# A two-layer metaformer kernel: the per-head ends of each chunk turned on DVE instead of multiplied on PE, and the last half-batches of the second experts scaled on DVE

## The chip, the cores and the metric

The kernel runs on one core of one Trainium2 chip. The metric is device time in microseconds (us) from start to end of one execution; lower is better. PE is the matrix engine, DVE the vector engine, ACT the scalar engine, POOL the GpSimd engine, SP the engine that issues DMAs.

## The reference

The input is four batches of 1024 tokens with 256 channels. Two layers follow each other, each a mixer and then a pair of experts:

```python
x = x + _L0_conv_ref(_ln_c(x), ...)        # mixer 0: gated linear attention (mLSTM), 8 heads of 64
t = t + _L0_ffn_ref(_ln_t(t), ...)         # experts 0: best 2 of 8 per batch, 256 -> 512 -> 256, then layer norm
x = x + _L1_conv_ref(_ln_c(x), ...)        # mixer 1: softmax(nf adj nf^T) over 1024 tokens
t = t + _L1_ffn_ref(_ln_t(t), ...)         # experts 1
```

Two pieces matter here. In mixer 0 each head has a running maximum over the tokens, for which gates are summed along time:

```python
lf = jax.nn.log_sigmoid(fg)
lc = jnp.cumsum(lf, axis=-1)
M = lc[..., :, None] - lc[..., None, :]
logD = jnp.where(mask, M + ig[..., None, :], -jnp.inf)
m = jnp.max(logD, axis=-1, keepdims=True)
```

The experts end with

```python
out = _layer_norm(out + x, gamma, beta)    # (x - mu) * rsqrt(var + eps) * gamma + beta
```

whose result is added to the tokens.

## The kernel before

**Mixer 0.** The tokens are cut into eight half-batches u = 0 to 7 of 512 tokens, and each into four chunks of 128. Every engine has its own program, a list of steps written out by hand, and the engines meet only through semaphores. In the body of the loop for u stand the attention steps of half-batch u (`scores`, `log_weights`, `attend` on PE; `weigh`, `take` on DVE; `exp_weights` on ACT) and, between them, the preparation of the half-batches after it. The gates of half-batch u + 1 lie with 32 rows, one for each chunk and head (row = 8 * chunk + head), on 128 columns, one for each token of a chunk. On DVE `gate_sums` makes the running sums (`row_n`) and the running maximum inside the chunk (`row_m`, L1276). Then each head needs the ends of its own four chunks in one row. Before, that is done with a product. DVE writes the 32 ends spread over four columns each (`ends`, L1278), PE multiplies them with a matrix that says which rows share a head (`heads`, L401, which writes a PSUM bank), and DVE reads the bank (`gate_max`, L1290), runs a scan over the four chunks (L1292), and corrects `row_m` with what came in (L1300, semaphore `m_ready`). Behind `m_ready` come, in turn, ACT `max_high` (L806), DVE `max_rest` (L1304), ACT `max_middle` (L810), DVE `max_low` (L1309, `parts_ready`); POOL has `exp_args` (L1054, L1055) and behind it `decayed_queries` (L1066) and `low_keys` (L1061). The next DVE steps are `take` (L1325, L1330), `weigh` (L1317) and `low_x` (L1233), and for `low_x` waits PE's next large step, `values` (L87 with m_wvx), then `up` of half-batch u + 2, whose first result ACT starts (L778) and DVE finishes (`taps`, L1245, L1249, L1250). In the last such loop body (u = 6) there is no half-batch u + 2, so `values` waits for nothing of `low_x`, and PE goes on to `columns` (L445), which waits for ACT's `exp_rows` (L814 to L817).

**The ring of PSUM banks.** `up`, `keys`, `heads`, `values`, `turn_x`, `turn` and others take their result's bank from a ring of four. `claim` lets PE wait until the bank's user of four claims earlier has been read:

```python
r = len(TAKEN)
if r >= NG:
    pe.wait_ge(*freed(*TAKEN[r - NG]))
```

The claims of a loop body with even u from 2 on, around the place, are: `key_tokens` (read by DVE's `scaled_keys`, L1339), `down` (read by DVE's `add`, L1385), `keys`, `keys`, `heads`, `turn_x`, `turn_x`, `turn`, `turn`, `values`. With odd u the first of these is `decays`, not `key_tokens`; with u = 0 there is no `down`.

**Second experts (`experts` with layer = 1).** The eight half-batches h = 0 to 7 run as a pipeline. For each h PE makes the hidden layer (`first`) and, one half-batch behind, the four token tiles of the output (`second`). DVE adds them to the bias part, and takes mean and variance (`sum_rows`, `sum_stats`, L2176 to L2187). POOL takes the root (`roots`, L2009, L2011), ACT scales (`normalise`, L1966), and POOL multiplies by gamma, adds beta and adds to X (`tail`, L2018, L2021, L2024: twelve passes of 128x256). The last half-batch (h = 7) goes another way: for each tile DVE takes the statistics (L2279, L2281), subtracts the mean and multiplies by gamma in one pass (L2282), POOL takes the root (L2068), DVE scales and adds beta in one pass (L2264, `last_tail`), POOL adds to X (L2072, L2075). SP stores half-batches 0 to 6 as 512 KB each and the last four tiles as 128 KB each, in order, each when `z_done` says that X is complete.

## Time and profile before

| what | before |
|---|---|
| median of 3 runs | 1235.06 us (1234.82 to 1236.27) |
| the profiled execution, its own time | 1241.41 us |
| its span in the trace | 1239.6 us |
| busy: PE, DVE, ACT, POOL | 1106.5, 917.1, 756.5, 664.3 us |
| mixer 0 | from the start to about 582 us |
| second experts | from about 1035 us to the end |
| `second`, one tile of 128x256 | 24 products (L87 to L89), 0.109 us from start to start |
| the last 512 KB store | issued at 1229.63, its data move from about 1230.5 |
| the last 128 KB store | issued at 1237.0, landed 1.7 us later |
| the running sum on 32x128 (L1271), DVE | 0.41 us |

The profiled execution is 6.4 us longer than the median; its trace is used for where time lies, and differences worked out from it are taken off the median. An engine's busy time says nothing on whether it is waited for; that is read from the waits and the order of starts. In the timelines a row gives start, duration, engine, line, operation, output and input tiles, and in brackets the idle time ahead of it with what ended it.

### The profile page before, as it was taken

How to read it: one execution, taken by the hardware profiler on the slowest of the kernel's cores; microseconds unless marked ns; L12 is line 12 of the kernel's file. 1: busy time of each engine (PE TensorE's matmuls, PEld its weight loads, DVE VectorE, ACT ScalarE, POOL GpSimd, SP SyncE). 2: the span in 40 equal slices, each digit the busy share in tenths (PEclk: the TensorE clock that was granted, in tenths of full speed). 3: DMA queues.
4: the chain of work that ended last, by engine and by line, in shares of the span. 5: the costliest groups of instructions: out<-in, count | busy, mean ns of one | idle time of the engine just before them, and what ended most of it. 6: DMA issues, size and time to landing. Idle time of an engine off the chain costs nothing.

```text
span 1239.6 us, 24532 instructions
## 1 busy us (share of the span) xinstructions
PE 1106.5 (89%) x8868; PEld 795.7 (64%) x8868; DVE 917.1 (74%) x2232; ACT 756.5 (61%) x1488; POOL 664.3 (54%) x742
## 2 busy tenths in 40 slices
PE   5798988898889988988899999999989989899996
PEld 4566766666666766767466667666656566566664
DVE  5768878796868887775776755788888885766654
ACT  5675766677576767652766656464747553776661
POOL 2125645656445646675144655665656663166465
PEclk9998989898999999898999989999999999999998
DMA  9000000000000000000520100062525242123001
GB/s 296 1 2 1 2 2 1 1 2 1 2 2 1 2 2 1 2 1 9 171 77 26 65 2 1 16 115 46 98 38 101 57 88 94 61 77 129 17 19 51
DMA packets 98344, 52.05 MB, mean 42 GB/s; under 512 B 70884, under 2 KB 93544, under 8 KB 98000
## 3 DMA queue, kind: packets, MB, share of 16 engines
q1 hardware_dynamic: 97808, 49.89, 15.9%
q8 instruction: 71, 1.16, 0.4%
q10 hardware_dynamic: 416, 0.59, 0.1%
q14 instruction: 49, 0.40, 0.1%
HBM read 29.50 MB, written 4.19 MB: 27 GB/s over the span
## 4 chain that ended last, share of the span: by engine, by line
issue 16%; POOL 12%; PE 10%; POOLq 7%; DVE 4%; ACT 1%; DVEq 1%
PE ps L87 3%; PE ps L89 3%; PE ps L88 3%; POOL y L2035 2%; POOLq L2609 2%; POOLq L2616 2%; POOL m_y L2617 2%; POOL y L2021 1%; POOL X L2024 1%; POOL y L2018 1%; ACT y L1966 1%; POOL u L2049 1%; POOLq L2010 1%; DVE m_mn L2721 1%; POOLq L2634 1%
## 5 line engine op out<-in xcount | busy, mean ns | idle before, releaser
L87 PE MATMUL ps<-w,hp 128*128 128x256 f16 x768 | 210.2, 274 | 11.1 <-ACT m_y L2544 3.9
L88 PE MATMUL ps<-w,hp 128*128 128x256 f16 x768 | 210.1, 274 | 0.0
L89 PE MATMUL ps<-w,hp 128*128 128x256 f16 x768 | 210.1, 274 | 0.0
L2169 DVE TENSOR_TENSOR hp<-ps,hp 128x512 f16<-128x512 f32 x128 | 87.9, 688 | 76.8 <-ACT ps L1959 76.5
L1958 ACT ACTIVATE hp<-ps,b 128x512 f16<-128x512 f32 x128 | 89.1, 696 | 58.5 <-PE ps L89 56.7
L830 ACT ACTIVATE m_dbuf<-m_lw,m_cols 128x128 f32<-128x128 f32 x256 | 73.0, 375 | 53.9 <-PE m_lw L483 53.6
L87 PE MATMUL ps<-uf,w 128*128 128x512 f16 x256 | 98.1, 383 | 5.8 <-DVE uf L2144 3.1
L88 PE MATMUL ps<-uf,w 128*128 128x512 f16 x256 | 98.0, 383 | 0.0
L89 PE MATMUL ps<-uf,w 128*128 128x512 f16 x256 | 98.0, 383 | 0.0
L87 PEld LDWEIGHTS ps<-w,hp 128*128 128x128 f16 x768 | 75.4, 98 | 31.8 <-issue 7.9
L88 PEld LDWEIGHTS ps<-w,hp 128*128 128x128 f16 x768 | 75.4, 98 | 17.4 <-issue 0.3
L1959 ACT ACTIVATE ps<-ps,b 128x512 f32<-128x512 f32 x128 | 85.4, 667 | 0.0
L2009 POOL TENSOR_TENSOR yrstd<-yvar,consts 128x4 f32<-128x4 f32 x14 | 14.3, 1019 | 128.7 <-DVE yvar L2187 128.7
L89 PEld LDWEIGHTS ps<-w,hp 128*128 128x128 f16 x768 | 75.4, 98 | 9.0
L1066 POOL TENSOR_TENSOR m_xs<-m_xa,m_xs 128x512 f32<-128x512 f32 x28 | 36.0, 1286 | 83.4 <-ACT m_xs L839 82.0
L503 PE MATMUL m_av<-m_vext,m_pbuf 128*128 128x65 f32 x512 | 76.1, 277 | 1.3 <-DVE m_num L1325 1.2
L503 PEld LDWEIGHTS m_av<-m_vext,m_pbuf 128*128 128x128 f32 x512 | 73.1, 207 | 4.3 <-DVE m_num L1325 2.7
L2035 POOL TENSOR_TENSOR y<-u,b 128x256 f32<-128x256 f32 x64 | 48.4, 789 | 50.6 <-DVE b L2163 48.4
L1250 DVE SCALAR_TENSOR_TENSOR m_xa<-m_g,m_pc,m_xa 128x509 f32<-128x509 f32 (+2 forms) x96 | 71.4, 744 | 2.4
L87 PE MATMUL m_g<-m_xn,m_wup 128*128 128x512 f16 x128 | 50.6, 395 | 18.4 <-DVE m_xa L1250 13.8
L1077 POOL TENSOR_TENSOR m_vroot<-m_vsum,consts 128x16 f32<-128x16 f32 x15 | 43.4, 2895 | 33.2 <-DVE m_vsum L1364 33.2
L2531 ACT ACTIVATE hp<-ps,m_mn 128x1024 f16<-128x1024 f32 x32 | 35.5, 1111 | 41.4 <-DVE m_mn L2721 41.3
(409 smaller groups left out, 3510.7 us busy)
## 6 DMA issues: line engine op xcount, KB each, us to landing
s<-in_e_w SPq DMA_DIRECT2D x30, 512.0 KB, 4.1
out<-X SPq DMA_DIRECT2D x7, 512.0 KB, 2.9
X<-in_x SPq DMA_DIRECT2D x3, 1024.0 KB, 11.3
sb<-in_e_b SPq DMA_DIRECT2D x16, 128.0 KB, 6.2
X<-in_x SPq DMA_DIRECT2D x2, 512.0 KB, 7.5
m_sz<-in_blocks SPq DMA_DIRECT2D x1, 1024.0 KB, 8.2
s<-in_e_w SPq DMA_DIRECT2D x8, 128.0 KB, 2.3
m_sel<-in_sel SPq DMA_DIRECT2D x1, 768.0 KB
```

What stands on the lines that cost most here:

```text
L87: pe.matmul(out, a[0], b[0], start=start, stop=False)
L88: pe.matmul(out, a[0], b[1], start=False, stop=False)
L89: return pe.matmul(out, a[1], b[0], start=False, stop=stop)
L503: t = pe.matmul(num_part(h), pbuf[hf][:, slot * P:(slot + 1) * P], vext[k % 2][:, h * VW:(h + 1) * VW], start=not has_carry(k), stop=par = ...
L830: t = act.activation(dbuf[g % 2][:, t0], lw[:, t0], ACT.Exp, bias=col(k, 2, slot_head(4 * hf + s)))
L1066: pool.tensor_tensor(xs[k % 2][:, :, :], xa[k // TU % 3][:, :, chunk_cols(k)], xs[k % 2][:, :, :], ALU.mult).then_inc(xs_ready, 1)
L1077: pool.tensor_tensor(vroot[:, :], vsum[:, :], K["neg_half"][:, 0:1].broadcast_to([P, 2 * NH]), ALU.pow)
L1250: t = dve.scalar_tensor_tensor(out=x[:, m, s:HALF], in0=src[:, 0:HALF - s], scalar=pc[:, m, j:j + 1], in1=x[:, m, s:HALF], op0=ALU.mult, o ...
L1958: act.activation(hp[:, h % 2, 0, j, :], bank(i)[:, :], ACT.Gelu, bias=b1[:, h // 2 % 2, s, f:f + 1])
L1959: act.activation(bank(i)[:, :], bank(i)[:, :], ACT.Gelu, bias=b1[:, h // 2 % 2, s, f:f + 1]).then_inc(g_ready, 1)
L2035: pool.tensor_tensor(y[:, h % 2, n, :], u[:, h % 2, n, :], b2[:, h // 2 % 2, :], ALU.add).then_inc(ub_ready, 1)
L2169: dve.tensor_tensor(hp[:, h % 2, 1, j, :], bank(i)[:, :], hp[:, h % 2, 0, j, :], ALU.subtract).then_inc(h_lo, 1)
```

## The change

In mixer 0 the step `heads` goes away on PE, with its bank, its two semaphores and DVE's copy of the result. DVE writes the ends spread over 32 columns (a head's own column group) where it wrote 4, turns both 32x32 blocks with one transpose, and sums each chunk's eight columns. `gate_max` is no step of its own any more: its work stands right behind `gate_sums`, so ahead of `add` and `scaled_keys`, which it followed before. The eight filling products of the start stand ahead of `log_weights(0)` where they stood ahead of `heads(0)`.

In the second experts half-batch 6 goes the way of half-batch 7: DVE centres its four tiles and multiplies by gamma, and later, one tile at a time between the tiles of half-batch 7, scales and adds beta; POOL only adds to X. ACT's `normalise(6)` and POOL's `tail(6)` are gone. Half-batch 7 signals by semaphores of its own (`zl_ready`, `zl_done`), and the very last addition to X is done by DVE.

```diff
@@ mixer0, tensor
-            def heads(u):
-
-                o = claim("heads", u)
-                pe.wait_ge(ends_ready, u + 1)
-                pe.matmul(o[0:64, 0:2 * TU], head_sel[R, TU:TU + 64], ends[R, :], start=True,
-                          stop=True).then_inc(ring_full, 1)
...
-            keep_busy(pe, av[:, 0:P], K["ident"], FILL_GATES)
-            heads(0)
             values(0)
             up(1, 0)
+            keep_busy(pe, av[:, 0:P], K["ident"], FILL_PARTS)
             log_weights(0)
...
                     keys(2 * u + 2, 1)
-                    heads(u + 1)
                 if on:
                     attend(g + 5)
@@ mixer0, vector
-                dve.tensor_scalar(ends[R, TU:], head_sel[R, 0:TU], row_n[R, P - 1:P], -1.0, ALU.mult, ALU.mult)
+                dve.tensor_scalar(ends[R, NR:], head_sel[R, TU:], row_n[R, P - 1:P], -1.0, ALU.mult, ALU.mult)
...
-                dve.tensor_scalar(ends[R, 0:TU], head_sel[R, 0:TU], row_m[R, P - 1:P], None,
-                                  ALU.mult).then_inc(ends_ready, 1)
+                dve.tensor_scalar(ends[R, 0:NR], head_sel[R, TU:], row_m[R, P - 1:P], None, ALU.mult)
...
-            def gate_max(u):
-
-                dve.wait_ge(ring_full, full("heads", u))
-                dve.tensor_copy(tops[R, :], bank("heads", u)[R, 0:2 * TU]).then_inc(heads_read, 1)
+                dve.drain()
+                dve.transpose(turned[R, :], ends[R, :])
+                dve.drain()
+                dve.tensor_reduce(tops[R, :], turned[R, :].rearrange("p (c h) -> p c h", h=NH), AX_X, ALU.add)
                 dve.drain()
                 dve.tensor_tensor_scan(dm[R, 1:TU + 1], tops[R, 0:TU], tops[R, TU:], dm[R, 0:1], ALU.max, ALU.add)
...
                 if nxt:
-                    gate_max(u + 1)
                     max_rest(u + 1)
@@ experts, gpsimd
         roots(LAST - 1)
-        tail(LAST - 1)
...
+        if out is None:
+            tail(LAST - 1)
...
+        else:
+            for n in range(TH):
+                last_root(n)
+                finish(LAST - 1, n, (z_ready, tile(LAST - 1, n + 1)), z_done)
+                if n >= 1:
+                    finish(LAST, n - 1, (zl_ready, n), zl_done)
@@ experts, vector
+        if out is not None:
+            dve.wait_ge(small_in, 32)
+            for n in range(TH):
+                centred(LAST - 1, n)
         for n in range(TH):
...
+            centred(LAST, n)
+            if out is not None:
+                if n == 0:
+                    dve.wait_ge(y_rstd, LAST)
+                scaled(LAST - 1, n, z_ready)
             if n >= 1:
                 last_tail(n - 1)
         dve.drain()
         last_tail(TH - 1)
+        if out is not None:
+            dve.drain()
+            dve.wait_ge(zl_done, TH - 1)
+            t = tile(LAST, TH - 1)
+            dve.tensor_tensor(X[:, t, :], X[:, t, :], y[:, 1, TH - 1, :], ALU.add).then_inc(zl_done, 1)
```

`finish(h, n, ready, done)` waits for `ready` and adds tile n of half-batch h to X; `centred` is the pass with mean and gamma, `scaled` that with the root and beta.

What the diff does to DVE's order in the loop body of u = 2 (gates of half-batch 3). Before:

```order
L1278 TENSOR_SCALAR m_ends<-m_head_sel,m_row_m 32x4
L1283 COPY m_dm<-m_dm 32x1
L1385 TENSOR_TENSOR X<-X,m_g 128x512
L1339 TENSOR_TENSOR m_ktw<-m_g,m_cols 128x512
L1290 COPY m_tops<-m_g 32x8
L1292 SCALAR_TENSOR_TENSOR m_dm<-m_tops,m_dm 32x4
```

The same place in the changed kernel:

```order
L1267 TENSOR_SCALAR m_ends<-m_head_sel,m_row_m 32x32
L1271 COPY m_dm<-m_dm 32x1
L1276 STREAM_TRANSPOSE m_turned<-m_ends 32x64
L1278 TENSOR_REDUCE m_tops<-m_turned 32x8
L1280 SCALAR_TENSOR_TENSOR m_dm<-m_tops,m_dm 32x4
L1282 TENSOR_TENSOR m_own<-m_dm,m_head_sel 32x4
L1283 TENSOR_TENSOR m_peak<-m_dm,m_tops 32x4
L1285 TENSOR_REDUCE m_start<-m_own 32x1
L1286 TENSOR_TENSOR m_dm<-m_dm,m_peak 32x4
L1288 TENSOR_SCALAR m_row_m<-m_row_m,m_start 32x128
L1373 TENSOR_TENSOR X<-X,m_g 128x512
L1327 TENSOR_TENSOR m_ktw<-m_g,m_cols 128x512
```

The copy out of PSUM has become a transpose and a reduction, and `add` (X) and `scaled_keys` (m_ktw) have moved from ahead of the scan to behind the last step of the chain.

DVE's end of the program, from the statistics of half-batch 6 to the second tile of half-batch 7, before:

```order
L2187 TENSOR_SCALAR yvar<-ymv 128x4
L2176 TENSOR_TENSOR y<-y,ps 128x256
L2179 BN_STATS yst<-y 128x6
L2279 BN_AGGR ymv<-yst 128x2
L2281 TENSOR_SCALAR yvar<-ymv 128x1
L2282 SCALAR_TENSOR_TENSOR y<-y,ymv,gam 128x256
```

and in the changed kernel:

```order
L2188 TENSOR_SCALAR yvar<-ymv 128x4
L2261 SCALAR_TENSOR_TENSOR y<-y,ymv,gam 128x256 x4
L2177 TENSOR_TENSOR y<-y,ps 128x256
L2180 BN_STATS yst<-y 128x6
L2291 BN_AGGR ymv<-yst 128x2
L2293 TENSOR_SCALAR yvar<-ymv 128x1
L2261 SCALAR_TENSOR_TENSOR y<-y,ymv,gam 128x256
L2265 SCALAR_TENSOR_TENSOR y<-y,yrstd,bet 128x256
```

Four centring passes for half-batch 6 stand ahead of the first tile of half-batch 7, and one scaling pass of half-batch 6 behind each tile's own.

## Rows read from the trace of the kernel before

**Rows 1.** Waits, mixer 0: who waited, for whom, total us, times, longest.
```profile
PE m_g L401 <- DVE m_ends L1278: 10.2, 5, 3.0
PE m_g L401 <- DVE m_ktw L1339: 6.2, 3, 2.4
```

**Rows 2.** Timeline, DVE, loop body u = 2: gates of half-batch 3.
```profile
228.70 2.13 DVE L1276 TENSOR_TENSOR_SCAN m_row_m<-m_row_i 32x128 f32<-32x128 f32 x1
230.91 0.22 DVE L1278 TENSOR_SCALAR m_ends<-m_head_sel,m_row_m 32x4 f32<-32x4 f32 x1
...
231.20 0.69 DVE L1385 TENSOR_TENSOR X<-X,m_g 128x512 f32<-128x512 f32 x1
231.80 0.68 DVE L1339 TENSOR_TENSOR m_ktw<-m_g,m_cols 128x512 f32<-128x512 f32 x1
...
233.21 0.22 DVE L1292 TENSOR_TENSOR_SCAN m_dm<-m_tops,m_dm 32x4 f32<-32x4 f32 x1
...
234.11 0.28 DVE L1300 TENSOR_SCALAR m_row_m<-m_row_m,m_start 32x128 f32<-32x128 f32 x1
234.76 0.39 DVE L1304 TENSOR_TENSOR m_row_r<-m_row_m,m_part 32x128 f32<-32x128 f32 x1 [0.38 <-ACT m_part L806]
236.21 0.79 DVE L1309 TENSOR_TENSOR m_part<-m_row_r,m_part 32x128 bf16<-32x128 f32 x1 [1.06 <-ACT m_part L810]
```

**Rows 3.** Timeline, POOL, the same stretch.
```profile
228.66 1.90 POOL L1079 TENSOR_TENSOR m_sq<-m_num,m_vroot 128x1024 f32<-128x1024 f32 x1
...
235.56 1.29 POOL L1066 TENSOR_TENSOR m_xs<-m_xa,m_xs 128x512 f32<-128x512 f32 x1 [0.16 <-issue]
236.81 2.34 POOL L1061 TENSOR_TENSOR m_kf<-m_kf,m_kf 128x512 f16<-128x512 f32 x2
```

**Rows 4.** Timeline, PE, the same stretch: the head product and the next values.
```profile
232.54 0.38 PE L401 MATMUL m_g<-m_ends,m_head_sel 32*64 32x8 f32 x2 [1.88 <-DVE m_ktw L1339]
...
240.29 0.39 PE L87 MATMUL m_g<-m_wvx,m_xn 128*128 128x512 f16 x1 [0.79 <-DVE m_xn L1233]
```

**Rows 5.** Timeline, DVE, loop body u = 1: gates of half-batch 2.
```profile
163.49 0.22 DVE L1278 TENSOR_SCALAR m_ends<-m_head_sel,m_row_m 32x4 f32<-32x4 f32 x1
...
164.72 0.22 DVE L1292 TENSOR_TENSOR_SCAN m_dm<-m_tops,m_dm 32x4 f32<-32x4 f32 x1
```

**Rows 6.** Timeline, PE, loop body u = 6: columns of half-batch 7.
```profile
508.28 0.24 PE L445 MATMUL m_g<-ident,m_row_r 32*128 32x32 f32 x1
```
**Rows 7.** Timeline, ACT, loop body u = 6: the last of exp_rows.
```profile
505.71 0.19 ACT L817 ACTIVATE m_dm<-m_dm 32x4 f32<-32x4 f32 x1
```

**Rows 8.** Timeline, DVE: first wait for taps, loop bodies u = 2 and u = 3.
```profile
243.90 0.16 DVE L1249 COPY m_halo<-m_g 128x3 f32<-128x3 f32 x1 [1.51 <-ACT m_xa L778]
...
311.31 0.22 DVE L1245 SCALAR_TENSOR_TENSOR m_xa<-m_halo,m_pc,m_xa 128x3 f32<-128x3 f32 x1 [3.19 <-ACT m_xa L778]
```

**Rows 9.** Stretches in loop body u = 3: busy us of PE, PEld, DVE, ACT, POOL, granted clock, DMA.
```profile
303.00:306.00 3.00, 1.16 (x9) 0.86 (x8) 2.72 (x8) 2.67 (x8) 2.84 (x3) 1.00 0.00 0
306.00:310.00 4.00, 3.98 (x11) 1.52 (x12) 2.12 (x5) 0.60 (x1) 3.84 (x4) 0.57 0.00 0
```

**Rows 10.** Timeline, DVE, the end of the program.
```profile
1230.35 0.49 DVE L2264 SCALAR_TENSOR_TENSOR y<-y,yrstd,bet 128x256 f32<-128x256 f32 x1 [6.29 <-POOL yrstd L2068]
...
1232.88 0.41 DVE L2176 TENSOR_TENSOR y<-y,ps 128x256 f32<-128x256 f32 x1
...
1234.21 0.48 DVE L2282 SCALAR_TENSOR_TENSOR y<-y,ymv,gam 128x256 f32<-128x256 f32 x1
1234.61 1.56 DVE L2264 SCALAR_TENSOR_TENSOR y<-y,yrstd,bet 128x256 f32<-128x256 f32 x2
```

**Rows 11.** Timeline, POOL, the end of the program.
```profile
1236.25 0.72 POOL L2075 TENSOR_TENSOR X<-X,y 128x256 f32<-128x256 f32 x1 [0.36 <-DVE y L2264]
```

**Rows 12.** Stretches of 1 us at the end, columns as in rows 9.
```profile
1227.00:1228.00 1.00, 0.34 (x4) 0.06 (x1) 0.00 (x0) 0.00 (x0) 1.00 (x2) 1.00 0.00 0
...
1231.00:1232.00 1.00, 0.00 (x0) 0.00 (x0) 0.78 (x3) 0.00 (x0) 0.64 (x1) 0.71 1.02 347
```

More of the change, by code:

```diff
@@ L49 @@
 GROW = 96
-FILL_GATES, FILL_PARTS = 8, 0
+FILL_PARTS = 8
 PC_TAP, PC_CB, PC_NW, PC_SKIP = 0, TAPS, TAPS + 1, TAPS + 2
@@ L143, in mixer0 @@
         gb = sb("gb", [64, 1])
-        head_sel = sb("head_sel", [64, TU + 64])
+        head_sel = sb("head_sel", [64, TU + NR])
         sel = sb("sel", [GROW, NR, P], BF16)
@@ L169, in mixer0 @@
         row_r, row_l, row_n, row_i, row_m = (sb("row_" + n, [GROW, P]) for n in "rlnim")
-        dm, ends, tops = sb("dm", [64, ND]), sb("ends", [64, 2 * TU]), sb("tops", [64, 2 * TU])
+        dm, ends, turned = sb("dm", [64, ND]), sb("ends", [64, 2 * NR]), sb("turned", [64, 2 * NR])
+        tops = sb("tops", [64, 2 * TU])
         own, start, peak = sb("own", [64, TU]), sb("start", [64, 1]), sb("peak", [64, TU])
@@ L202, in mixer0 @@
             "gk_hi", "gk_lo", "ga_hi", "ga_lo", "gvx_hi", "gvx_lo", "wvx_hi", "wvx_lo"))
-        gate_n, ends_ready, heads_read = sem("gate_n"), sem("ends"), sem("heads_read")
+        gate_n = sem("gate_n")
         init_done, consts_hi = sem("init_done"), sem("consts_hi")
@@ L250, in freed @@
                 return gate_in, at[0] + 1
-            if kind == "heads":
-                return heads_read, at[0] + 1
             if kind == "kf":
@@ L1509, in _ @@
             gate_sums(0)
-            gate_max(0)
             max_rest(0)
@@ L1749, in experts @@
      uf_lo, h_full, g_ready, h_lo, b2_ready, ub_ready, y_full, y_read, y_stats, y_rstd, z_ready, z_done,
-     x_out, v_var, v_root, u_first, *w1_q) = (sem(L + n) for n in names)
+     x_out, v_var, v_root, u_first, zl_ready, zl_done, *w1_q) = (sem(L + n) for n in names)
     w1_in, w2_in = (w1_in0, w1_in1), (w2_in0, w2_in1)
@@ L1816, in store @@
         def store(t, count):
-            sp.wait_ge(z_done, t + count)
+            if t < LAST * TH:
+                sp.wait_ge(z_done, t + count)
+            else:
+                sp.wait_ge(zl_done, t - LAST * TH + count)
             sp.dma_start(out[t * P:(t + count) * P, :].rearrange("(n p) c -> p n c", p=P),
@@ L1996, in scalar @@
             front.high_nf(0, 1)
-        normalise(LAST - 1)
+        if out is None:
+            normalise(LAST - 1)
         if front is not None:
@@ L2063, in gpsimd, with last_root @@
                 v_root_of(5)
-        roots(LAST - 1)
-        tail(LAST - 1)
-        for n in range(TH):
+        def last_root(n):
             pool.wait_ge(y_stats, LAST + n + 1)
@@ L2069, in gpsimd, with finish @@
                                ALU.pow).then_inc(y_rstd, 1)
-            if n >= 1:
-                pool.wait_ge(z_ready, tile(LAST, n))
-                pool.tensor_tensor(X[:, tile(LAST, n - 1), :], X[:, tile(LAST, n - 1), :], y[:, 1, n - 1, :],
-                                   ALU.add).then_inc(z_done, 1)
-        pool.wait_ge(z_ready, tile(LAST, TH))
-        pool.tensor_tensor(X[:, tile(LAST, TH - 1), :], X[:, tile(LAST, TH - 1), :], y[:, 1, TH - 1, :],
-                           ALU.add).then_inc(z_done, 1)
+        def finish(h, n, ready, done):
+            pool.wait_ge(*ready)
+            pool.tensor_tensor(X[:, tile(h, n), :], X[:, tile(h, n), :], y[:, h % 2, n, :], ALU.add).then_inc(done, 1)
+        roots(LAST - 1)
+        if out is None:
+            tail(LAST - 1)
+            for n in range(TH):
+                last_root(n)
+                if n >= 1:
+                    finish(LAST, n - 1, (z_ready, tile(LAST, n)), z_done)
+            finish(LAST, TH - 1, (z_ready, tile(LAST, TH)), z_done)
+        else:
+            for n in range(TH):
+                last_root(n)
+                finish(LAST - 1, n, (z_ready, tile(LAST - 1, n + 1)), z_done)
+                if n >= 1:
+                    finish(LAST, n - 1, (zl_ready, n), zl_done)
     def vector(dve, front=None):
@@ L2257, in vector, with centred, scaled @@
                 front.low_weights()
+        def centred(h, n):
+            dve.scalar_tensor_tensor(out=y[:, h % 2, n, :], in0=y[:, h % 2, n, :], scalar=ymv[:, h % 2, n, 0:1],
+                                     in1=gam[:, :], op0=ALU.subtract, op1=ALU.mult)
+        def scaled(h, n, ready):
+            dve.scalar_tensor_tensor(out=y[:, h % 2, n, :], in0=y[:, h % 2, n, :], scalar=yrstd[:, h % 2, n:n + 1],
+                                     in1=bet[:, :], op0=ALU.mult, op1=ALU.add).then_inc(ready, 1)
         def last_tail(n):
@@ L2263, in last_tail @@
                 dve.wait_ge(small_in, 32)
-            dve.scalar_tensor_tensor(out=y[:, 1, n, :], in0=y[:, 1, n, :], scalar=yrstd[:, 1, n:n + 1],
-                                     in1=bet[:, :], op0=ALU.mult, op1=ALU.add).then_inc(z_ready, 1)
+            scaled(LAST, n, z_ready if out is None else zl_ready)
+        if out is not None:
+            dve.wait_ge(small_in, 32)
+            for n in range(TH):
+                centred(LAST - 1, n)
         for n in range(TH):
@@ L2901, in arrange @@
         a[name] = c(bits.astype(np.uint16)).view(np.uint32)
-    head_sel = np.zeros((TU * NH, TU + 64), f)
+    head_sel = np.zeros((TU * NH, TU + TU * NH), f)
     head_sel[rows, rows // NH] = 1
-    head_sel[:, TU + 32:] = rows[:, None] % NH == rows[None, :] % NH
+    head_sel[:, TU:] = rows[:, None] % NH == rows[None, :] % NH
     a["head_sel"] = head_sel
```

5 lines of the change are left out of this document (1 added, 4 removed).

## The prediction

> **What bounds the kernel now.** I read the waits of mixer 0 first. PE stood 10.2 us before the head products for DVE's `ends`, five times, and 6.2 us, three times, for the bank that `scaled_keys` frees [rows 1]. That is 16.4 us, but it is the price only if PE is what the half-batch waits for, so I next followed one loop body in DVE's timeline. For the gates of half-batch 3 DVE runs from `ends` at 230.91 to `max_low` at 236.21 [rows 2], then `take`, `weigh` and `low_x`, and PE's `values` starts at 240.29 after a wait for `low_x` [rows 4]. So between 232.9 and 240.3 the path is DVE's chain of small steps (with ACT in its middle), not PE: PE's stand before the head product at 232.54 is followed by another at 240.29. What the change is worth per half-batch is what DVE's chain gets shorter, not what PE waited.
>
> At the end of the program DVE stands 6.29 us before L2264, for a root of POOL [rows 10]; POOL was busy with its twelve passes for half-batch 6. PE's last product ends about 1227.34 [rows 12], while the last addition to X starts at 1236.25 and ends at 1236.97 [rows 11]: this end is bound by POOL.
>
> **Mixer 0, the chain per half-batch.** Removed: PE's product and DVE's copy. Added: a transpose of 32x64 and a reduction over 32x64, each behind a drain. No row shows this transpose. Its nearest rows are small passes on 32 rows: 0.22 for 32x4, 0.28 for 32x128 [rows 2]. I take 0.25 for the transpose and 0.22 for the reduction, 0.07 each for the drain (the gaps seen between dependent small passes); from below it could be 0.1 less, from above, if the transpose went at twice the time of a 32x128 pass (0.56), 0.3 more. From the start of `ends` to the scan that makes 0.14 for the memset or copy between, then 0.07 + 0.25 + 0.07 + 0.22 + 0.07, with the rest of the first drain about 0.95 us. The wider `ends` pass (32 columns, not 4) costs some 0.03 and is in it.
>
> Before, the same stretch was 230.91 to 233.21 = 2.30 us for half-batch 3, where `add` and `scaled_keys` stand in it and PE answers late, and 163.49 to 164.72 = 1.23 us for half-batch 2 [rows 2, 5]. So the scan comes 1.35 us earlier in the first kind (half-batches 3 and 5; 7 is told below) and 0.28 us in the second (1, 2, 4, 6). Half-batch 0, at the start, has 0.9 on both sides: nothing.
>
> `add` and `scaled_keys` (0.60 each from start to start [rows 2]) now stand behind L1300. In the second kind only one of them is there, and DVE waited 0.38 for ACT anyway, so `max_rest` stays early enough: ACT's `max_middle` stands behind `read_keys` and sets the pace. Gain 0.28 each, 1.1 in four. In the first kind both are there: `max_rest` starts 0.24 + 1.2 = 1.44 us behind L1300, not 0.65. POOL's L1066 starts 235.56 - 234.11 = 1.45 us behind L1300 [rows 2, 3]. These two collide: at 228.66 POOL's L1079 (1.90 us) started 0.04 before DVE's scan, and the scan took 2.13 us [rows 2, 3], where the running sum of that shape takes 0.41. If DVE is first the gain is the full 1.35; if POOL is first, `max_rest` ends some 1.3 later and the gain is about 0.1. I take the middle, 0.7, twice: 1.4 (0.2 to 2.7).
>
> Half-batch 7 has no `low_x` ahead of `values`. Its `columns` start at 508.28, though `exp_rows` was done at 505.71 + 0.19 = 505.90 [rows 6, 7]: 2.4 us of PE being late, which began with the head product behind `scaled_keys`. With `attend`, `scores` done in that wait, PE is not late. I take 2.4 (1.3 if PE runs it at half clock, 3.7 if `exp_rows` comes earlier too).
>
> Chain in mixer 0: 1.1 + 1.4 + 2.4 = 4.9 us less (2.6 to 7.5).
>
> **What the freed PE time triggers.** `attend` and `scores`, which PE did right ahead of `turn_x`, now run while DVE is in its chain, and PE then stands in front of `turn_x`, of `turn`, and most of all of `values`. In loop body u = 3 the trace shows what such a stand can cost: PE was busy 1.16 of 3.00 us up to 306, then the granted clock was 0.57 from 306 to 310 (1.2 GHz most of the time) [rows 9], `values` and `up` ran in it, and DVE waited 3.19 us for the first `conv` result instead of 1.51 [rows 8]: 1.68 us lost on the path. Of the six half-batches with `up` behind `values` this is the only one now. With PE's work moved ahead of the stand I expect it in three, so two more: +3.4 us. The bounds are none (-1.7) and all six (+8.4).
>
> **The start.** The eight fillers move behind `values(0)` and `up(1, 0)`, still ahead of the wait for `parts_ready`. Nothing: they fill the wait that was there, as they take about 2 us of it.
>
> **The end of the program.** POOL loses twelve passes and gets four additions. DVE gets four centring passes, four scaling passes and one addition. A pass costs 1234.61 - 1234.21 = 0.40 us, and from the tile's sum to its own centring pass it is 1234.21 - 1232.88 = 1.33 us [rows 10]. A tile of half-batch 7 on DVE is thus 1.33 + 3 x 0.40 = 2.53 us, just under the 24 x 0.109 = 2.6 us that PE needs for one; the four first passes (1.6 us) fill DVE's wait for PE and the 6.29 us that go away. So DVE is with PE when the last tile is complete: sum at 1227.5, statistics 1228.8, centring 1228.8 to 1229.2, scaling of (6,3) to 1229.65, of (7,2) to 1230.05, of (7,3) to 1230.5. POOL adds (6,3) and (7,2) at 0.69 to 0.72 each [rows 11], and DVE adds (7,3) behind them, at 1231.3 to 1231.7 if nothing collides. The scan above was held by a POOL pass for the whole of it, so the last passes of the two engines may take turns: from 1228.8 four passes of DVE (1.6), two of POOL (1.4), DVE's addition (0.4) and some waits make 1232.4. I take that, 0.7 later than without collisions: X is complete at 1232.4, not 1236.97. That is 4.6 us.
>
> The Trainium skill, "SBUF — State Buffer", section "Who interferes with whom", says that a DVE instruction with two SBUF inputs and a GpSimd one that reads SBUF exclude each other, and that whichever issues first holds the port for its whole length. All eight passes that the change gives to DVE are of that kind, so the rule speaks against the change; by it the end costs the 0.7 that I took, without it the sum below would be 6.0 us in place of 5.3. The trace agrees with it at L1276, 2.13 us.
>
> But SP stores in order, and the 512 KB of half-batch 6 now go with the last tiles: 1 MB from about 1231.8 (the store is issued at 1230.85, and data move about 0.95 later), at 347 GB/s [rows 12] 3.0 us, done about 1234.9; the span ends 0.9 later, 1235.8. Saved: 1239.6 - 1235.8 = 3.8 us. Bounds: 5.3 without collisions and with stores at no more cost, 2.5 if the collisions double and the stores queue.
>
> **Sum.** -4.9 + 3.4 - 3.8 = -5.3 us against the profiled execution's span of 1239.6 (its own time 1241.41). That execution is 6.4 us over the median; I take the difference off the median of 1235.06: 1229.8 us.
>
> **Rivals.**
> *The clock takes the gain.* If `values` and `up` fall into 1.2 GHz in all six half-batches: -4.9 + 8.4 - 3.8 = -0.3, 1234.8 us. For it speaks that PE then has less to do between `scores` and `values` than in the stretch of [rows 9]; against it that it came only once in six, though PE waited before.
> *The clock stays.* None, and the collisions go DVE's way: -7.5 - 1.7 - 3.8 = -13, at the middle -10.4: 1224.7 us.
> *Slower.* DVE's two steps behind `add` fall under POOL's whole row of passes: L1066 and both of L1061 (1.29 + 2.34 us [rows 3]) ahead of `max_low`, which would end 1.45 + 1.29 + 2.34 = 5.1 us behind L1300, where it ends 2.9 behind it now. That is +2.1 in each of seven: +14.7 - 4.9 - 3.8 = +6.0, 1241.1 us. It decides if POOL gets the port again between its own passes. Against it: `max_low` ran with L1066 in 0.79 us and ended 0.15 after it, not after L1061 [rows 2, 3].
> *The mixer gives nothing,* since each body finds its own next wait, and the end saves 2.5: 1232.6 us.
>
> **How the numbers follow.** Forecast 0.50 (own range 1226.5 to 1233), clock takes the gain 0.16, clock stays 0.18, slower 0.05, mixer nothing 0.11. The range of 8 in 10 is 1223.5 to 1235.2. 0.2% is 2.5 us, about what a measurement of this kernel can tell from none. Faster by more: 0.48 of the forecast, 0.18, half of the last, making 0.72; within: 0.02, 0.14, 0.05, 0.01 of the slower case's near edge, making 0.20; slower: the rest with misjudged prices, 0.08.
>
> **What would show it.** After: no L401 and no DVE wait of 6.29 at the end; the transpose at 0.2 to 0.3 us; from `ends` to the scan about 0.95 us in all half-batches; PE's wait before `values` longer than 0.79; DVE's waits for the first `conv` result at 1.5 or 3.2 us, whose count settles the clock; the end at about 8.5 us behind PE's last product, not 12.3. I am wrong if `max_rest` ends late in more than two half-batches, if the transpose is over 0.6 us, or if the last store lands over 4 us after the last addition.

## The result and the profile after

The changed kernel is slower: 1252.32 us median of 4 runs (1245.29 to 1253.86), against 1235.66 (1234.82 to 1236.46) for the kernel before beside it. The ratio is 1.0108, 95% interval 1.0066 to 1.0149 (the two medians alone give 1.0135). The forecast was 1229.8 us. The profiled execution took 1253.86 us with a span of 1252.1, 12.5 more than the 1239.6 of before.

| place | before | after | difference |
|---|---|---|---|
| mixer 0 done (its first router product) | 582.7 | 596.9 | +14.2 |
| second experts start (the same product) | 1035.4 | 1051.8 | +2.2 in between |
| PE's last product ends | 1227.34 | 1243.02 | -0.7 in the experts |
| from there to the end of the span | 12.26 | 9.08 | -3.2 |

The loss is made in mixer 0, the end gives about what was forecast. The code between the two did not change, and its 2.2 us lie within the spread of that stretch over all the kernels here (451.3 to 457.6 us; before 452.6, after 454.8). I looked for the loss first where the forecast had put a gain, in DVE's chain of small steps. The timeline of DVE after, gates of half-batch 3, answers to [rows 2]:

```profile
234.52 0.23 DVE L1267 TENSOR_SCALAR m_ends<-m_head_sel,m_row_m 32x32 f32<-32x32 f32 x1
234.68 0.14 DVE L1271 COPY m_dm<-m_dm 32x1 f32<-32x1 f32 x1
234.89 0.23 DVE L1276 STREAM_TRANSPOSE m_turned<-m_ends 32x64 f32<-32x64 f32 x1
235.19 0.21 DVE L1278 TENSOR_REDUCE m_tops<-m_turned 32x8 f32<-32x64 f32 x1
235.48 0.22 DVE L1280 TENSOR_TENSOR_SCAN m_dm<-m_tops,m_dm 32x4 f32<-32x4 f32 x1
...
236.39 0.28 DVE L1288 TENSOR_SCALAR m_row_m<-m_row_m,m_start 32x128 f32<-32x128 f32 x1
236.69 0.69 DVE L1373 TENSOR_TENSOR X<-X,m_g 128x512 f32<-128x512 f32 x1
237.30 0.68 DVE L1327 TENSOR_TENSOR m_ktw<-m_g,m_cols 128x512 f32<-128x512 f32 x1
238.01 1.22 DVE L1292 TENSOR_TENSOR m_row_r<-m_row_m,m_part 32x128 f32<-32x128 f32 x1
239.60 0.79 DVE L1297 TENSOR_TENSOR m_part<-m_row_r,m_part 32x128 bf16<-32x128 f32 x1 [0.37 <-ACT m_part L799]
```

The transpose takes 0.23 us and the reduction 0.21, and from `ends` to the scan over the chunks it is 235.48 - 234.52 = 0.96 us, as put down (0.95), where it was 2.30. So the new operations are not dear. One step is late, `max_rest` (L1292 here), which took 1.22 us in half-batches 3 and 5, where it took 0.39 before [rows 2] (`max_low` is L1297 here). POOL's timeline says why; its row answers to the first pass in question of [rows 3], L1066 there and L1055 here:

```profile
237.79 1.29 POOL L1055 TENSOR_TENSOR m_xs<-m_xa,m_xs 128x512 f32<-128x512 f32 x1 [0.16 <-issue]
```

POOL started 0.22 us ahead of DVE, and DVE's pass ends at 239.23, after POOL's 239.08. The Trainium skill, "SBUF — State Buffer", section "Who interferes with whom", says that a DVE instruction with two SBUF inputs and a GpSimd one that reads SBUF contend, that the port pair which they share is an exclusive lock, and that the order of issue decides who blocks the other; the trace agrees, with these 1.22 us. Even so `max_low` ends 240.39 - 234.45 = 5.94 us behind the end of the running maximum (L1265), against 237.00 - 230.83 = 6.17 before. The chain is shorter in every half-batch. The loss must stand behind it, and the timeline of PE shows it (answers to [rows 4]; the products of `attend` and `scores` end ahead of the first row):

```profile
236.16 0.23 PE L89 MATMUL m_sc<-m_xa,m_kf 64*128 64x128 f16 x2
238.03 1.47 PE L356 MATMUL m_g<-ident,m_xn 128*128 128x128 f32 x8 [1.65 <-DVE m_ktw L1327]
...
240.73 1.12 PE L510 MATMUL m_g<-ident,m_sq 128*128 128x128 f32 x4 [0.37 <-ACT m_kf L838]
243.68 0.61 PE L87 MATMUL m_g<-m_wvx,m_xn 128*128 128x512 f16 x1 [1.84 <-DVE m_xn L1222]
...
248.35 0.63 PE L89 MATMUL m_g<-m_xn,m_wup 128*128 128x512 f16 x1
248.91 0.24 PE L437 MATMUL m_g<-ident,m_row_r 32*128 32x32 f32 x1
```

Before, `values` began at 240.29 with 0.39 us for a product [rows 4], and `columns` at 242.99, 2.70 us later. Now each of the twelve products of `values` and `up` takes 0.61 to 0.63, and `columns` comes 5.23 us behind `values`. The stretches of before and then of after (columns as in [rows 9]) show the granted clock beside what PE did ahead of it:

```profile
232.54:236.90 4.36, 4.36 (x34) 4.01 (x34) 2.18 (x9) 2.40 (x6) 2.18 (x4) 0.50 0.00 0
236.90:240.29 3.39, 2.60 (x20) 2.26 (x17) 3.09 (x9) 3.04 (x8) 3.23 (x3) 0.82 0.00 0
240.29:243.00 2.71, 2.71 (x13) 1.11 (x13) 2.11 (x5) 0.60 (x1) 2.41 (x4) 1.00 0.02 6
```

```profile
234.00:238.00 4.00, 2.39 (x35) 2.08 (x32) 3.40 (x13) 1.70 (x5) 1.18 (x4) 1.00 0.00 0
238.00:243.68 5.68, 3.44 (x16) 2.65 (x17) 4.91 (x10) 4.17 (x11) 5.01 (x4) 0.55 0.01 3
243.68:248.91 5.23, 5.23 (x13) 1.65 (x13) 2.11 (x5) 0.60 (x1) 4.18 (x5) 0.51 0.00 0
```

Before, PE's stand came ahead of the head product, the clock was 0.50 (1.2 GHz) right behind it, under `attend` and `scores`, and 1.00 again when `values` began. DVE was the engine waited for in those microseconds, so the slow products cost nothing. After, `attend` and `scores` run at 1.00 ahead of the stands, and PE is then busy only 2.39 of 4.00 and 3.44 of 5.68 us. The low stretch begins in the second of these and lies on all of `values` and `up`, where ACT and DVE wait for PE. The waits say the same. First PE's, then DVE's (who waited for whom, total us, times, longest; they answer to [rows 1] and [rows 8]):

```profile
PE m_g L87 <- DVE m_xn L1222: 11.8, 7, 2.3
PE m_g L356 <- DVE X L1373: 7.5, 3, 2.8
PE m_g L356 <- DVE m_ktw L1327: 6.2, 3, 3.0
```

```profile
DVE m_xa L1234 <- ACT m_xa L767: 19.1, 8, 4.0
DVE m_halo L1238 <- ACT m_xa L767: 13.4, 6, 4.0
```

The 16.4 us of waits at L401 have become 13.7 us of waits at L356, ahead of `turn_x`. And DVE's waits for the first `conv` result, 12.4 and 5.8 us before, are 19.1 and 13.4, and the longest is 4.0 us in both, where it was 3.19 and 1.51 [rows 8].

To see all half-batches at once I took three starts per half-batch from the timelines of PE and DVE: the end of the running maximum, the first product of `values`, and `columns`. Between the last two lie twelve products (six for half-batch 7), 2.70 us at 2.4 GHz and 5.23 us at 1.2.

| half-batch | 1 | 2 | 3 | 4 | 5 | 6 | 7 |
|---|---|---|---|---|---|---|---|
| before: `values` to `columns`, us | 2.70 | 2.70 | 2.70 | 4.38 | 2.69 | 2.69 | 2.28 |
| after | 5.23 | 4.60 | 5.23 | 5.24 | 5.23 | 5.23 | 2.70 |
| before: running maximum to `columns` | 10.85 | 11.09 | 12.16 | 12.78 | 12.16 | 11.09 | 9.72 |
| after | 12.90 | 12.67 | 14.46 | 13.30 | 14.46 | 13.29 | 8.05 |

Of these 78 products 11 ran at 1.2 GHz before, and 75 after. That is 30.8 - 17.9 = 12.9 us more between `values` and `columns` in half-batches 1 to 6, and 0.4 in half-batch 7. Up to `values`, on the other hand, all seven half-batches are shorter, by 4.0 us together. So the whole way from the running maximum to `columns` is 89.1 us where it was 79.9, +9.3.

At the end of the program the last steps of DVE and POOL are (answer to [rows 10, 11]):

```profile
1243.13 0.42 DVE L2177 TENSOR_TENSOR y<-y,ps 128x256 f32<-128x256 f32 x1
...
1244.81 0.48 DVE L2261 SCALAR_TENSOR_TENSOR y<-y,ymv,gam 128x256 f32<-128x256 f32 x1 [0.25 <-issue]
1245.21 1.74 DVE L2265 SCALAR_TENSOR_TENSOR y<-y,yrstd,bet 128x256 f32<-128x256 f32 x3
1247.56 0.42 DVE L2307 TENSOR_TENSOR X<-X,y 128x256 f32<-128x256 f32 x1 [0.61 <-POOL X L2062]
```

```profile
1245.77 1.76 POOL L2062 TENSOR_TENSOR X<-X,y 128x256 f32<-128x256 f32 x2 [0.59 <-DVE y L2265]
```

The stand of 6.29 us is gone, and X is complete at 1247.98, 4.96 us behind PE's last product (forecast 5.06). The stores (stretches of 1 us) then take the rest:

```profile
1248.00:1249.00 1.00, 0.00 (x0) 0.00 (x0) 0.00 (x0) 0.00 (x0) 0.00 (x0) 0.50 1.03 347
...
1250.00:1251.00 1.00, 0.00 (x0) 0.00 (x0) 0.00 (x0) 0.00 (x0) 0.00 (x0) 0.50 0.70 232
```

### The profile page after: what moved, and what is told of

The parts are those of the page before. It is cut to its first block, busy times and chain, and to the rows that moved or that the text cites. A ratio compares the mean times of both kernels' runs of the same rounds, so it can differ in the third digit from the quotient of the medians.

```text
span 1252.1 us, 24510 instructions
## 1 busy us (share of the span) xinstructions
PE 1117.0 (89%) x8852; PEld 792.8 (63%) x8852; DVE 922.3 (74%) x2249; ACT 755.1 (60%) x1484; POOL 658.7 (53%) x733
## 4 chain that ended last, share of the span: by engine, by line
PE 15%; issue 14%; POOL 9%; POOLq 6%; DVE 5%; DVEq 2%; ACT 1%
PE ps L87 5%; PE ps L88 5%; PE ps L89 5%; POOLq L2629 2%; POOL y L2025 2%; POOLq L2636 2%; POOL m_y L2637 2%; POOL y L2011 1%; DVEq L2179 1%; POOL y L2008 1%; PE ps L1845 1%; POOL u L2039 1%; POOL X L2014 1%; POOLq L2654 1%; POOL v_sm L2616 1%
## 5 line engine op out<-in xcount | busy, mean ns | idle before, releaser
L1947 ACT ACTIVATE hp<-ps,b 128x512 f16<-128x512 f32 x128 | 89.1, 696 | 59.1 <-PE ps L89 57.3
L1055 POOL TENSOR_TENSOR m_xs<-m_xa,m_xs 128x512 f32<-128x512 f32 x28 | 36.1, 1289 | 100.0 <-ACT m_xs L828 98.6
L88 PEld LDWEIGHTS ps<-w,hp 128*128 128x128 f16 x768 | 75.6, 98 | 17.5
L87 PE MATMUL m_g<-m_xn,m_wup 128*128 128x512 f16 x128 | 53.8, 420 | 16.1 <-DVE m_xa L1239 13.5
L1066 POOL TENSOR_TENSOR m_vroot<-m_vsum,consts 128x16 f32<-128x16 f32 x15 | 43.4, 2895 | 32.9 <-DVE m_vsum L1352 32.9
```

The lines of the kernel that those rows point to most:

```text
L87: pe.matmul(out, a[0], b[0], start=start, stop=False)
L88: pe.matmul(out, a[0], b[1], start=False, stop=False)
L1055: pool.tensor_tensor(xs[k % 2][:, :, :], xa[k // TU % 3][:, :, chunk_cols(k)], xs[k % 2][:, :, :], ALU.mult).then_inc(xs_ready, 1)
L1066: pool.tensor_tensor(vroot[:, :], vsum[:, :], K["neg_half"][:, 0:1].broadcast_to([P, 2 * NH]), ALU.pow)
L1947: act.activation(hp[:, h % 2, 0, j, :], bank(i)[:, :], ACT.Gelu, bias=b1[:, h // 2 % 2, s, f:f + 1])
```

## The experiments

Theory: PE's stands have moved, and with them the low clock, from products that nobody waits for to products that set the pace. Rivals: POOL's hold on `max_rest` costs the time; the added work on DVE costs it. The twelve ran in four groups (4, 4, 3 and 1), each on a chip of its own with runs of the kernel before: 1240.6, 1241.1, 1240.7 and 1240.7 us. The ratios are to these; one with its whole interval below 1 beats the kernel before.

**The two parts apart.** The first kernel has mixer 0 and its constants of after, and the experts of before; the second the other way round.

```
 mixer only:  heads(u + 1), gate_max  ->  dve.transpose, dve.tensor_reduce
              (fillers at the start moved too); experts as before
 end only:    mixer 0 as before;
              the last two half-batches of the second experts scaled on DVE, as after
```

> The change in mixer 0 alone; the second experts as before. Theory (clock): the loss of the changed kernel (12.5 us of span, 14.2 of them by the end of mixer 0) is made in mixer 0, because PE's attend and scores run early and PE then stands idle ahead of values, which with up runs at 1.2 GHz. Rival (port): the loss is made there too, but by DVE's max_rest (L1292), held 1.22 us by POOL in half-batches 3 and 5. Rival (end): part of the loss is made in the second experts. Clock and port: about 1235.7 + 12.5 + 3.2 = 1251 to 1256 us, mixer 0 ending 14 us late. End: under 1248 us.

> The change in the second experts alone; mixer 0 as before. From PE's last product to the end of the span the changed kernel takes 9.1 us, the kernel before 12.3. All theories that put the loss in mixer 0: 3.2 us less than before, 1232.5 us (1231.5 to 1233.5). If the end gives part of the loss: 1235 us or more.

Measured: the mixer alone 1252.38 us (6 runs), ratio 1.0095 (1.0067 to 1.0123); mixer 0 ends at 594.2, and 72 of the 78 products ran at 1.2 GHz. The end alone 1236.35 us (12 runs), ratio 0.9952 (0.9927 to 0.9978); from PE's last product to the end it is 8.71 us. So the end is worth 4.2 us by the medians (by the ratio 6, with an interval from 3 to 9), which bears out the 3.8 put down, and the whole loss is the mixer's. Both ranges were put down from a kernel before of 1235.7 us, and on this chip it ran at 1240.6. So the end alone lies above its 1231.5 to 1233.5, and the mixer alone is inside its range with a loss of 12 us, not 16.

**Fillers in the stands.** Small products that nobody uses (fillers), into a free bank, in PE's two stands. The wait for `exp_done` makes sure that the bank is free.

```
+                if nxt:
+                    pe.wait_ge(exp_done, g + 8)
+                    keep_busy(pe, lw[:, 0:P], K["ident"], 8)
                 if nxt2:
                     turn_x(u + 2, 0)
 ...
+                if nxt2:
+                    keep_busy(pe, lw[:, 0:P], K["ident"], 10)
                 if nxt:
                     values(k + 4)
```

> The changed kernel with filling products on PE where it now stands in mixer 0: eight ahead of turn_x (behind a wait for exp_weights that is over by then) and ten ahead of values, each 0.125 us at 2.4 GHz. Nothing else is computed with them. Theory (clock): the stretch of values and up is granted 2.4 GHz again, DVE's first wait for conv falls from 4.0 to 1.5 us in most half-batches, 1.7 to 2.5 us back in each of six: 1238 to 1243 us. Rival (port): the wait for POOL stays, fillers do nothing or delay values: 1252 to 1256 us.

Measured 1231.23 us (6 runs), ratio 0.9921 (0.9890 to 0.9951). PE, half-batch 3, in that kernel:

```profile
232.04 2.05 PE L95 MATMUL m_lw<-ident 128*128 128x128 f32 x16
233.93 1.04 PE L356 MATMUL m_g<-ident,m_xn 128*128 128x128 f32 x8
...
236.94 2.40 PE L95 MATMUL m_lw<-ident 128*128 128x128 f32 x20
239.41 0.39 PE L87 MATMUL m_g<-m_wvx,m_xn 128*128 128x512 f16 x1
```

No product of the 78 ran at 1.2 GHz. The lines here are 5 higher than after. `max_rest` (L1297) still takes 1.22 us in half-batches 3 and 5, and the transpose stands where it stood: both rivals fall as the main cause. It came out below my 1238 to 1243. On the way from the running maximum to `columns` the gain is 89.1 - 74.4 = 14.7 us, at the upper end of what I had put down (six times 1.7 to 2.5), but mixer 0 as a whole is 23.7 us shorter (573.2, not 596.9). The other 9 us lie in parts of mixer 0 that I had left out. In half-batch 1 the ten fillers ahead of `values` took 3.90 us, not 2.40, and held it up.

**The old stand put back, without its product.** PE waits for the chunk ends in front of `attend`, as it did for the head product, and uses nothing of them.

```
                     keys(2 * u + 2, 1)
+                    pe.wait_ge(ends_ready, u + 2)
                 if on:
                     attend(g + 5)
```

> The changed kernel with one wait more: PE waits, where the head product stood, until DVE has written ends, and then goes on with attend and scores. No product, no bank; only the stand is back. Theory (clock): PE's work lies again right ahead of turn_x and values, the clock is as in the kernel before there, and a kernel with a wait more is faster: 1236 to 1243 us. Rival (port): the wait changes nothing for DVE's chain: 1252 to 1255 us. Rival (banks: turn_x waits for add and scaled_keys, which now come late): 1252 us or more.

Measured 1233.01 us (9 runs), ratio 0.9948 (0.9926 to 0.9971). A kernel with one more wait, in which PE stands 13.0 us in seven waits, beats the changed kernel, which has no such wait, by 20 us as the ratios have it (1.0108 against 0.9948), and the kernel with the mixer alone by 19, of which the end explains 4. It is also below the 1236 to 1243 that I had put down. This is the experiment that carries the explanation, since no arithmetic was added. `values` starts as far behind the running maximum as in the changed kernel (9.23 us in half-batch 3 in both, 55.0 and 55.7 us over the seven half-batches), but from `values` to `columns` it is 17.7 us over the seven, not 33.5, with none of the 78 products at 1.2 GHz. Its stretches of PE, half-batch 3, are those of before again:

```profile
230.85:234.30 3.45, 3.45 (x33) 3.02 (x33) 2.92 (x12) 1.39 (x3) 1.27 (x3) 0.62 0.00 0
234.30:239.72 5.42, 2.54 (x18) 2.06 (x16) 4.67 (x10) 4.05 (x10) 4.76 (x4) 0.93 0.01 3
239.72:242.42 2.70, 2.69 (x12) 1.10 (x13) 2.11 (x5) 0.60 (x1) 2.40 (x4) 1.00 0.00 0
```

The clock falls to 0.62 in the stretch where it costs nothing and is 1.00 at `values`, although PE stands 2.30 us right ahead of it.

**`max_rest` first on DVE.**

```
+                if nxt:
+                    max_rest(u + 1)
                 if old:
                     add(2 * u - 1)
                 if on and has_next(k + 3):
                     scaled_keys(k + 3)
-                if nxt:
-                    max_rest(u + 1)
```

> The changed kernel with one thing moved on DVE in the loop body of mixer 0: the gate steps `max_rest` stand ahead of `add` and `scaled_keys` and no longer behind them. Collision theory (the loss comes from POOL's `weigh` and conv passes holding up `max_rest`, 0.4 to 0.9 us in half-batches 3 and 5, and what follows from it): the max pass of the running maxima falls from 1.22 us to about 0.4 in half-batches 3 and 5 and the time falls by half of the 12 us or more, to 1242 to 1246 us. Clock theory (the loss comes from PE standing ahead of `turn_x` and `values` and running what follows at 1.2 GHz): the pass is short again, but `scaled_keys` is now later by two steps, PE waits as long or longer, the time at 1.2 GHz in mixer 0 stays near 100 us, and the time is 1248 to 1256 us on this chip, as for the changed kernel's mixer alone (1252.4).

Measured 1237.09 us (12 runs), ratio 0.9983 (0.9964 to 1.0003). Both expectations missed: the collision's by 5 us, the clock's by 11. DVE and PE, half-batch 3:

```profile
236.97 0.39 DVE L1292 TENSOR_TENSOR m_row_r<-m_row_m,m_part 32x128 f32<-32x128 f32 x1 [0.37 <-ACT m_part L795]
```

```profile
238.74 1.97 PE L356 MATMUL m_g<-ident,m_xn 128*128 128x128 f32 x8 [2.42 <-DVE m_ktw L1327]
240.50 1.75 PE L510 MATMUL m_g<-ident,m_sq 128*128 128x128 f32 x8
242.50 0.39 PE L87 MATMUL m_g<-m_wvx,m_xn 128*128 128x512 f16 x1 [0.25 <-DVE m_xn L1222]
```

The pass is back at 0.39, and the steps up to `max_low` are 1.1 us shorter in half-batches 3 and 5. That is 2.2 us of the 15 by which this kernel beats the changed one (ratios 0.9983 and 1.0108). The rest is clock again: the stand before `turn_x` is longer (2.42 us), but the slow stretch now ends in the transposes, `values` has only 0.25 us to wait, and 33 products of 78 are at 1.2 GHz, not 75. So the collision is a cause too, of a small direct size. How much of the clock's part hangs on the 1.1 us and how much on the new order of waits, this kernel does not tell apart. The clock theory as I had written it, that the clock stays low because PE waits as long as before, was too simple.

**With both cures added to it,** fillers (8 and 10) or the stand:

```
 max_rest first, as above
+  the fillers of the third kernel      (first of the two)
+  the wait of the fourth kernel        (second of the two)
```

> The kernel of the last run (gate steps first on DVE) with the fillers of e3_fillers: 8 small products ahead of `turn_x` and 10 ahead of `values`, into a bank that is free there. Clock theory: the time at 1.2 GHz in mixer 0 is near 24 us, as in e3_fillers, and the chain keeps what the order gives it: 1226 to 1233 us, level with e3_fillers (1231.2) or 0 to 4 us under it. Collision theory: the fillers do nothing of their own, and it is level with the kernel without them.

> Gate steps first on DVE, and PE waits again for DVE's chunk ends where the head product stood, with no product behind the wait. Clock theory: PE keeps `attend` and `scores` for the time just ahead of `turn_x` and `values`, so the time at 1.2 GHz in mixer 0 falls to about 51 us as in e4_stand, and the time is 1228 to 1236 us, level with e4_stand (1233.0) or a little under it. A theory in which an added wait costs what it lasts (2 us in five half-batches) gives 10 us more than the first of these runs.

Measured 1231.81 us (6 runs), ratio 0.9934 (0.9915 to 0.9953), and 1232.43 us (6 runs), 0.9936 (0.9916 to 0.9955). Both have no product of the 78 at 1.2 GHz, and both are level with the kernels that keep the changed order. With the clock held, `max_rest` ahead of `add` is worth nothing that shows in the whole time. And with this order the stand or the fillers gain only some 5 us (1237.1 to 1232.4 and 1231.8), since fewer products ran slow without them.

**The same fillers in the kernel before.**

```
 kernel before
+  8 fillers ahead of turn_x, 10 ahead of values
```

> The kernel before, whole, with the same fillers as e3_fillers. It separates what the fillers give from what the change gives. The kernel before has 71 us at 1.2 GHz in mixer 0, the changed one 105, and with fillers 24. If the fillers take both to the same clock, and the change is worth what it was put at without the clock (4.9 us in the mixer's chain, 3 to 4 at the end), this kernel is about 8 us slower than e3_fillers: 1236 to 1240 us, 1 to 4 us faster than before. If the change gives nothing in the mixer even at a held clock, it is 3 to 4 us slower than e3_fillers: 1234 to 1236 us. If it is no slower than e3_fillers, the transpose gives nothing and the end nothing either.

Measured 1261.74 us (5 runs), ratio 1.0178 (1.0155 to 1.0201): 21 us slower, outside all that I had written. It is no control, and PE's timeline and stretches show why:

```profile
242.11 3.78 PE L95 MATMUL m_lw<-ident 128*128 128x128 f32 x16
245.68 1.61 PE L357 MATMUL m_g<-ident,m_xn 128*128 128x128 f32 x8
...
248.00 2.40 PE L95 MATMUL m_lw<-ident 128*128 128x128 f32 x20
250.24 0.38 PE L87 MATMUL m_g<-m_wvx,m_xn 128*128 128x512 f16 x1
```

```profile
242.11:245.68 3.57, 3.57 (x18) 3.57 (x17) 2.25 (x6) 1.97 (x6) 3.41 (x3) 0.50 0.00 0
```

PE goes from `scores` into `turn_x` without a stand there, and at 1.2 GHz, so 8 fillers take 3.57 us, and 10 more 2.24, where there were 0.79 us free. The same 18 products gained some 23 us in the changed kernel (ratio 0.9921 against 1.0108) and lost 21 in this one.

**One group of fillers at a time,** in the changed kernel.

```
 first:   10 fillers ahead of values only
 second:   8 fillers ahead of turn_x only
```

> The changed kernel with only the 10 fillers ahead of `values`, without the 8 ahead of `turn_x` (the wait for ACT's weights, which makes the fillers' bank free, stays where it was ahead of `turn_x`). The changed kernel runs `values` and `up` at 1.2 GHz in seven half-batches of seven; with both groups of fillers it ran them at 2.4 GHz in all. If the stand of 1.8 to 2.3 us ahead of `values` is what costs the clock, this kernel has them at 2.4 GHz too and takes 1231 to 1236 us. If the clock has already fallen in the stand ahead of `turn_x`, the 10 fillers run at half speed (2.4 us in place of 1.2), `values` comes later, the products are mostly at 1.2 GHz, and it takes 1245 to 1256 us. I expect the second: in half-batch 3 the granted clock from 238.0, ahead of the stand before `values`, was 0.55 already.

> The changed kernel with only the 8 fillers ahead of `turn_x`. If the stand ahead of `turn_x` is what costs the clock, `values` and `up` run at 2.4 GHz in five half-batches or more and the time is 1230 to 1237 us; if it is the stand ahead of `values`, the two stay at 1.2 GHz in most and the time is 1245 to 1254 us. I expect the first.

Measured 1240.43 us (12 runs), ratio 0.9996 (0.9978 to 1.0013), and 1242.94 us (12 runs), 0.9997 (0.9976 to 1.0018). Both are between, and I had expected neither. Ahead of `values` only: all 78 products ran at 2.4 GHz, but the fillers ahead of them did not in every half-batch. PE, half-batches 1 and 3:

```profile
105.30 4.45 PE L95 MATMUL m_lw<-ident 128*128 128x128 f32 x20
109.56 0.39 PE L87 MATMUL m_g<-m_wvx,m_xn 128*128 128x512 f16 x1
...
241.39 2.40 PE L95 MATMUL m_lw<-ident 128*128 128x128 f32 x20
243.86 0.39 PE L87 MATMUL m_g<-m_wvx,m_xn 128*128 128x512 f16 x1
```

In half-batches 1, 2 and 6 the ten took 4.45, 3.98 and 3.75 us: the clock was low already when they began (granted 0.50 from 103.0 to 107.5), as I had expected, and `values` starts 2.7, 1.8 and 1.4 us later behind the running maximum than in the changed kernel. In half-batches 3, 4 and 5 they took 2.40 to 2.56 us, at or near full clock, and `values` starts at most 0.3 us later. I had written 1.2 us for the ten at 2.4 GHz, because I had taken 0.125 us for one filler, which is the time of one of its two records. Ahead of `turn_x` only: 39 of 78 at 1.2 GHz. So neither stand alone accounts for the low clock in every half-batch; each group of fillers alone gives about 14 us, both together 23 (ratios 0.9996, 0.9997 and 0.9921 against 1.0108, which is itself uncertain by 5 us).

**The stand and 5 fillers ahead of `values`,** and its control: the same 5 fillers with mixer 0 of before and the end of after.

```
 first:   wait for the chunk ends ahead of attend;  5 fillers ahead of values
 second:  mixer 0 of before (with its head product); 5 fillers ahead of values
```

> The changed kernel with the wait for the chunk ends of e4_stand and 5 fillers ahead of `values`, where e4_stand's PE still stood 1.4 to 2.3 us. In e4_stand `values` and `up` ran at 2.4 GHz in all seven half-batches, so the clock theory sees nothing left there to win: 1230 to 1235 us, level with e4_stand (1233.0). A gain of more than 3 us would say that other products at 1.2 GHz, behind `columns`, cost time too.

> The control that the fillers in the whole kernel before were meant to be and were not: mixer 0 of before and the end of after (e2_end_only, 1236.4 us), with the same 5 fillers ahead of `values` as e11_stand_fill (1231.1) and none ahead of `turn_x`, where before has no stand. Before ran `values` and `up` at 2.4 GHz in five half-batches of seven, so the fillers can win at most the 2.4 us of the other two; they cost up to 0.3 us a body where PE stands only 0.7 to 0.8 us there. I expect 1234 to 1237 us, so that the mixer part of the change is worth 3 to 5 us once PE's clock is held. If it comes out at 1231 to 1232, level with e11_stand_fill, the mixer part is worth nothing even then; if at 1240 or more, the fillers are in PE's way here too and it is no control either.

Measured 1231.09 us (6 runs), ratio 0.9916 (0.9892 to 0.9941), and 1235.26 us (12 runs), ratio 0.9956 (0.9937 to 0.9975), each in its expected range. The first beats both kernels, by about 0.8% the one before. Their difference, 4.2 us, is what the transpose on DVE is worth when PE's clock is held in both (all 78 products at 2.4 GHz in the first, all but the first two or three of half-batch 7 in the second). The two ran on different chips; by the ratios it is 0.4%, give or take 0.3.

## Why the prediction was wrong

- **The new operations on DVE:** right. Transpose 0.23 us (put down 0.25), reduction 0.21 (0.22), `ends` to scan 0.96 (0.95), and 0.91 in the other kind.
- **The chain's sum, -4.9 us:** about right in size once the clock is taken out, in part by luck. In the kernel with the old stand put back, the way from the running maximum to `columns` is 10.38, 10.78, 11.93, 10.78, 11.95, 10.79 and 6.07 us for half-batches 1 to 7, 72.7 in all. Before it was 79.9, of which 2.4 was clock (1.68 in half-batch 4, 0.73 in half-batch 7, whose six products take 1.55 us at 2.4 GHz and took 2.28). So the chain is 4.8 us shorter. Against the kernel with the end alone, which has mixer 0 of before and no product at 1.2 GHz (76.5 us), it is 3.9. By the first measure its parts are: 1.4 in half-batches 1, 2, 4 and 6 (put down 1.1); 0.4 in 3 and 5 (1.4); 2.9 in 7 (2.4; 2.1 by the second measure). In 3 and 5 I had taken the middle between DVE first and POOL first; POOL was first both times, as `max_rest` came 1.62 us behind L1288, not 1.44, and POOL's pass 1.40. The sum came out near only because the parts missed on both sides.
- **The step that failed is "What the freed PE time triggers", the clock's +3.4 us.** It measured +12.9 in half-batches 1 to 6 and +0.4 in 7, beyond its upper bound of 8.4. The mechanism was named, its count and its price were not right. The count: I expected `values` and `up` at 1.2 GHz in three half-batches of six, and it was six, and half-batch 7 too. The price: I took 1.68 us from the one row that showed the loss, but in that half-batch only 7 of the 12 products ran at 1.2 GHz (0.63 us, not 0.39). All twelve cost 5.23 - 2.70 = 2.53. A worst case priced with it would have been 6 x 2.53 - 1.68 = +13.5, and the range would have reached to about 1240. That is still 12 us short: no term of the sum stood for the rest of mixer 0 (below, beyond `columns`).
- **What I did not see** was that the stand before the head product did something. I read it as time in which PE waited for nothing needed, and priced its removal from DVE's chain. In fact the low clock lay right behind it, on `attend` and `scores`, and `values` began at 1.00; without the stand it lay on `values` and `up`, and with the bare wait put back it did not. The stretch of 0.50 from 232.54 to 236.90 stands in the trace of before, and no step of the forecast used it.
- **Beyond `columns`:** mixer 0 lost 14.2 us, of which 9.3 on the way shown. Some 4.9 us lie elsewhere, as more products at 1.2 GHz behind `columns` and longer waits there (DVE L1313 for PE L501: 25.4 us in 13 waits, the longest 5.5, where before it was 22.4, the longest 3.0). About 2.2 us of it come between `columns` of half-batch 6 and the running maximum of half-batch 7 (55.7, not 53.5), and 2.2 behind the last `columns` (76.6, not 74.5). The kernel with the end alone, whose mixer is that of before, has 56.7 and 72.3 there, so single executions differ by as much. What decides these stretches stays open.
- **The end, -3.8 us:** the mechanism right, the size within 0.6. Measured -3.2 in the changed kernel, -3.55 in the profile of the end alone. X is complete 4.96 us behind PE's last product (put down 5.06), with the collisions between DVE and POOL about as taken (three passes 1.74 us, two additions 1.76). The store takes 4.1 us from there, not 3.4.
- **The rivals.** "The clock takes the gain" was the right one to name, and its 1234.8 us was 17.5 short. "Slower", through POOL's row of passes, did not come: `max_low` ends 240.39 - 236.39 = 4.0 us behind L1288, not 5.1, and only in two half-batches.
- **Open:** between the profile of before, with 11 products at 1.2 GHz, and the same mixer in the kernel with the end alone, with none, nothing in mixer 0 differs. Where the low stretches fall is not fixed by the program alone.
